# Mixer of a hybrid block: the second half's exponentials moved up on ScalarE, its z product and both Silu moved back

**Trace summary.** The page is one execution under the profiler, slowest core; times in us unless marked ns, Lnnn a source line. Parts: engine busy times, 40 slices in busy tenths (PEclk is TensorE's granted clock), DMA queues, the critical chain, the costliest instruction groups (busy, mean ns, idle before and its releaser), DMA issues. The chain is left out here.

```text
span 1890.2 us, 33640 instructions
## 1 busy us (share of the span) xinstructions
PE 1673.1 (89%) x9112; PEld 1259.1 (67%) x9113; DVE 1289.4 (68%) x2938; ACT 795.8 (42%) x1620; POOL 679.8 (36%) x788
## 2 busy tenths in 40 slices
PE   3789999999944999999993799999984799999997
PEld 3678878887733666666662688888873466666664
DVE  6368988888867666666664477777768566666664
ACT  2378888888731222222221444444431222222221
POOL 2223333233300555555552421211210355555554
PEclk9999999999955999999997899999995899999999
DMA  4000101010055232322325001100016123233232
GB/s 147 1 1 7 45 23 33 22 44 22 11 167 195 43 50 46 47 48 45 51 45 158 27 29 39 39 22 22 22 34 231 35 45 48 48 47 49 45 50 35
DMA packets 80312, 100.06 MB, mean 53 GB/s; under 512 B 18160, under 2 KB 71664, under 8 KB 79760
## 3 DMA queue, kind: packets, MB, share of 16 engines
q0 software_dynamic: 27408, 38.22, 12.7%
q1 hardware_dynamic: 49968, 56.11, 8.9%
q10 hardware_dynamic: 2896, 5.24, 0.8%
HBM read 63.50 MB, written 36.05 MB: 53 GB/s over the span
## 5 line engine op out<-in xcount | busy, mean ns | idle before, releaser
L642 PE MATMUL BK<-W,KEEP 128*128 x1136 | 545.8, 604 | 2.4 <-ACT KEEP L668 2.4
L642 PEld LDWEIGHTS BK<-W,KEEP 128*128 128x128 f32 x1136 | 195.9, 192 | 152.8 <-issue 146.9
L677 ACT ACTIVATE HIDDEN_HI<-BK 128x512 fp32r<-128x512 f32 x142 | 84.8, 597 | 469.1 <-PE BK L652 469.1
L234 PE MATMUL BK<-W_HI,HIDDEN_HI 128*128 x568 | 171.9, 303 | 3.3 <-DVE HIDDEN_LO L742 3.3
L609 POOL COPY IDC<-IDX 128x1 int32 (+1 forms) x142 | 104.0, 732 | 168.3 <-SPq L146 149.2
L236 PE MATMUL BK<-W_HI,HIDDEN_LO 128*128 x568 | 159.8, 281 | 0.0
L235 PE MATMUL BK<-W_LO,HIDDEN_HI 128*128 x568 | 159.4, 281 | 0.0
L611 POOL DMA_INDIRECT KEEP<-xn_dram,IDC x142 | 143.3, 1009 | 41.1 <-POOL IDC L609 41.1
L684 DVE COPY GATE<-KEEP 128x1 f32 x142 | 21.8, 154 | 191.7 <-PE BK L642 191.7
L975 DVE SCALAR_TENSOR_TENSOR PHASE<-PHASE 128x256 f32<-128x256 f32 x288 | 124.9, 500 | 38.0 <-ACT PHASE L1331 38.0
L693 DVE TENSOR_TENSOR KEEP<-BK,X 128x512 f32<-128x512 f32 x142 | 98.3, 692 | 70.1 <-PE BK L642 70.1
(11 more groups left out here) (296 smaller groups left out, 4396.3 us busy)
## 6 DMA issues: line engine op xcount, KB each, us to landing
W<-in_w SPq DMA_DIRECT2D x9, 1024.0 KB, 11.0
PHASE<-in_w SPq DMA_DIRECT2D x2, 4096.0 KB, 14.7
X<-in_b SPq DMA_DIRECT2D x2, 4096.0 KB, 24.1
X<-in_u SPq DMA_DIRECT2D x2, 2048.0 KB, 12.4
acc_dram<-X SPq DMA_DIRECT2D x16, 256.0 KB, 2.5
xn_dram<-W SPq DMA_DIRECT2D x16, 256.0 KB, 2.2
X<-acc_dram SPq DMA_DIRECT2D x16, 256.0 KB, 5.8
out<-X SPq DMA_DIRECT2D x16, 256.0 KB, 2.1
```

What stands on the lines that cost most here:

```text
L234: pe.matmul(out, hi, w_hi, start=start, stop=False)
L642: i = eng.matmul(BK[2 * p + n][:, :], XTF[:, p, k, :], W1v[:, ds(e, 1), k, n * HF:(n + 1) * HF], start=k == 0, stop=k == KD - 1)
L677: eng.activation(HTH[:, p], BK[5][:, :], ACT.Copy).then_inc(r["hth"], 1)
```

**Old kernel.**

| what | value |
|---|---|
| time, median of 3 runs | 1887.5 us (1886.56 to 1888.83) |
| profiled execution, its own time | 1891.96 us |
| its span in the profile | 1890.2 us |
| PE busy over the span | 1673.1 us (89%) |
| DVE / ACT / POOL busy over the span | 68% / 42% / 36% |
| 300 to 350 us (mixer): PE / DVE / ACT / POOL busy | 47.86 / 43.24 / 42.46 / 16.33 us of 50 |
| granted PE clock from 200 to 450 us | 1.00 |
| one ACT_TABLE_LOAD | 1.283 us |
| same instruction one chunk later (L1790 of half 0) | 326.27, then 353.22 us |

**Reference program.**

```
def mixer(u):                                   # L0_attn_a, u is (2, 2048, 256), layer-normed
    z, xBC, dt = split(u @ W_in.T, [512, 768, 8])
    xBC = silu(causal_conv4(xBC) + conv_b)      # x (512 = 8 heads x 64), B (128), C (128)
    dt = softplus(dt + dt_bias); A = -exp(A_log)
    for t in range(L):                          # state h: (batch, 8, 64, 128)
        h = h * exp(dt[t] * A) + (dt[t] * x[t])[..., None] * B[t]
        y[t] = einsum('bhpn,bn->bhp', h, C[t])
    y = (y + D * x) * silu(z)
    y = y * rsqrt(mean(y * y) + EPS) * norm_w
    return y @ W_out.T

x = u
x = x + mixer(layernorm(x))
x = x + moe(layernorm(x))                       # 8 experts, top 2
x = x + attention_over_batch(layernorm(x))
x = x + moe(layernorm(x))
return x
```

**Change tried.** In each chunk, ACT runs the exponentials of half 1 (decays) right behind the copy of x of half 0, ahead of the copy of x of half 1. Both Silu of z follow behind the square of the chunk before. PE runs the product z of half 1 behind `within` of half 1 and not behind `within` of half 0, and transposes y of half 0 ahead of the next stage's rows. DVE gates y of half 0 (outputs) behind from_state and increment of half 1.

```
@@ VectorE, mixer
                 some_taps(5, 7)
                 if c is not None:
                     mask(c, 1)
-                    outputs(c, 0)
                     from_state(c, 1)
                     increment(c, 1)
+                    outputs(c, 0)
                     within(c, 1)
                     rest(c, 0)
                     outputs(c, 1)
@@ ScalarE, mixer
                     xs(c, 0)
-                    zs(c, 0)
+                    decays(c, 1)
                     xs(c, 1)
-                    decays(c, 1)
                     if not (isinstance(c, int) and c == 0):
                         square(c - 1, 1)
-                    zs(c, 1)
+                    zs(c, 0)
                     if third:
                         next_normed(c - 3)
+                    zs(c, 1)
+                    yt(c, 0)
+                    if third:
                         next_transposed(c - 3, 7)
-                    yt(c, 0)
                     square(c, 0)
@@ TensorE, mixer
                     increment(c, 0)
                     within(c, 0)
-                    z(c, 1)
                     from_state(c, 1)
                     increment(c, 1)
                     within(c, 1)
+                    z(c, 1)
+                    y_back(c, 0)
                     if third:
                         next_transposed(c - 3, 7, 2 * c + 2)
-                    y_back(c, 0)
```

**After the run.** New time over old: 1.0444, so slower.

The changed kernel takes 1971.8 us (median of 4 runs, 1969.45 to 1973.42) against 1887.9 us before: a ratio of 1.0444, 95% interval 1.0426 to 1.0462. That is 84 us more, where 33 us were forecast. All of it lies in the mixer: its last `within` product starts at 606.1 us in the profile after, at 522.4 us before, 83.7 us apart (the two profiled spans differ by 80.7 us).

The account below looks back on a forecast made before the run. PE was taken to work through nearly all of each 26.95 us mixer chunk; 1.48 us for z plus 0.7 for the late copy, 2.2 us times 16 chunks, gave 35 us, less a little: 1921 us, 8 in 10 between 1907 and 1930.

Parts of the forecast that it names:

- the mask did not wait for the exponentials: Mixer, half 1: exponentials end about 330.2, 1.6 us before DVE comes to the mask, so earlier exponentials release nothing.
- z of half 1 filled a wait: PE, mixer: z of half 1 fills time PE would wait for the mask; behind within it adds 1.48 us per chunk.
- the sum: Mixer, per chunk: 1.48 us for z plus 0.7 us for the late copy, 2.2 us, times 16 chunks, 35 us.
- the late copy would move the mask by 0.7 us: ACT's copy of x of half 1, behind table load and exponentials, delays DVE's xdt and increment, moving the mask +0.7 us.
- the mask would move by no more than that 0.7 us: DVE and PE, half 1: mask and within move by the same +0.7 us as the increment.

**Why the prediction had the direction right and the size wrong.**

The main cause of the 84 us is that TensorE now waits 2.70 us in nearly every chunk for the mask of half 1, ahead of the product `within` that needs it, where it waited about 0.9. The z of half 1, which used to fill that time, now stands behind the wait (1.48 us a chunk), and the mask itself comes 1.44 us later; and behind these waits the granted clock falls to half for about 3 to 10 us. With ten useless products put into the wait (called the filled kernel here) the changed kernel took 1936.9 us and not 1971.8, with the clock at 1.00 throughout the stretch. So 35 of the 84 us are the clock, and 49 us remain at full clock, from the place of z and the later mask.

- That the mask did not wait for the exponentials, and that running them earlier would release nothing: right as far as the runs show. Running them ahead of the second copy of x, and nothing else, made `within` come 1.93 us later and took the kernel before from 1887.7 to 1939.4 us.
- That z of half 1 filled a wait, and would cost 1.48 us a chunk in its new place: right as a time at full clock. In the filled kernel the stretch from `within` to the next decay grew by 1.97 us, 1.48 of them z and 0.33 a wait for the second Silu, for which the sum had no term.
- That the late copy would move the mask by 0.7 us: about right. DVE's increment came 0.57 us later, and putting the copy back ahead of the exponentials, in the filled kernel, brought 8.0 us.
- The step that the mask would move by no more than that 0.7 us was wrong: it moved by 1.44. GpSimd's scaling of the state used to begin 0.15 us behind the start of the last tap of VectorE ahead of the mask, as it waited for the product from_state. Now it begins 0.25 us ahead of that tap, which took 1.26 us where it took 0.47. Holding the scaling back until the mask was written, in the filled kernel, gave 0.47 us again and 10.3 us of the time. Either part of the change is enough for it: the tap was as slow with z moved on TensorE alone, which brings from_state forward, and with the exponentials moved on ScalarE alone, which puts VectorE and GpSimd both behind the late copy. The prediction asked when each engine could start, and not what would then run beside it.
- The step that failed most was the sum, 2.2 us a chunk, because it took every product behind the wait at the speed it had before. After 2.70 us of idle time the products of z started 0.43 us apart and not 0.23, at a granted clock of 0.50, which is 1.2 GHz of 2.4. This was worth 1.3 to 3.7 us a chunk (chunks of 31.7 to 34.0 us against 30.4 in the filled kernel). The prediction's own terms already made the wait longer, by 1.48 + 0.7 us, and it never asked what the clock does behind such a wait. The trace before could have told: its clock was read from 200 to 450 us, where it stayed at 1.00 behind waits of 0.9 us, but in the last chunks of the mixer TensorE waited 2.96 us and the clock was at 0.50 from 505.4 to 508.8 us.
- The clock is not all that the sum lacked. At full clock a chunk grew from 26.95 to 30.4 us, by 3.4 and not 2.2, and the filled kernel's 1936.9 us lie above the forecast range of 1907 to 1930 us too.

The parts do not add up when tried alone. The move of z on TensorE by itself took 1979.7 us, more than the whole change; its trace shows TensorE waiting another 0.87 to 1.18 us for the next stage's rows, which ScalarE in its old order normalizes behind the late Silu. The exchange on ScalarE by itself took 1939.4 us. Either part alone already makes the wait 2.7 us long, slows the tap and brings the clock down, behind 12 of 14 such waits with the exchange alone. Of the 49 us at full clock, 10.3 are the slowed taps and 8.0 the late copy, if the two are taken as adding up; the other 31 are the place of z (1.48 us in each of 16 chunks is 24) and small waits behind it, a rest that no run separated.

The Trainium skill, page "TensorE: Matmul & The Clock Gate", section "What's actually happening", says that the array's clock has two states, 1.2 and 2.4 GHz, set by how busy the engine has been of late. The trace agrees: stretches show 0.50 and 1.00, and values between only where a stretch holds both. The same page, section "Wait — 56ns, not 53.3ns?", gives 427 ns from start to start for 512 columns at 1.2 GHz; the z products here were 0.43 us apart.

The Trainium skill, page "SBUF — State Buffer", section "SBUF: two separate sides", says that VectorE and GpSimd share one pair of ports, taken for a whole instruction by whichever starts first, while the other is blocked; on VectorE's side it names instructions with two SBUF inputs, against a GpSimd one that reads SBUF. The trace fits this: the tap that began 0.25 us behind the scaling ended 0.28 us past the scaling's end, after 1.26 us, and the same tap begun ahead of it took 0.47 us.

**What to carry to other kernels.**

Work that an engine does in a wait is free only there: ask what it fills before it is moved, and what the work behind it, now earlier, releases on other engines and runs beside. On TensorE a longer wait is priced with the clock behind it, not only with its own length; where products that follow a wait have a slower spacing than the same products elsewhere, look at the granted clock of that stretch first, and look through the whole trace before for a wait of the size that the change will make. A cheap test is to fill the wait with products that nobody reads: as long as they fit into it, what the time falls by is the clock's part.

**What the runs showed of the hardware that was not expected.**

- Useless work made a kernel faster: ten extra products in each chunk, 1971.8 to 1936.9 us.
- The clock's fall made equal chunks unequal. The wait was 2.70 us in nearly every chunk, and the chunks took 31.7 to 34.0 us, as the slow stretch behind the wait began earlier or later: `within` took 2.10 us in one and 3.02 in the chunk before. With the wait filled, all chunks from the fourth on took 30.3 to 30.4 us. With the exponentials alone moved, two waits of 2.70 us were followed by no fall at all, and those chunks took 28.86 us, the others 29.8 to 32.8.
- A tap of VectorE of 0.47 us took 1.26 us where a GpSimd operation of 1.22 us had begun 0.25 us ahead of it, and 0.47 us again where that operation was held back, or began 0.15 us behind it.
